# Windowed attention with 64-row matmuls: scores and values cut in row halves, and a new order on every engine

## The chip, the cores and the metric

The kernel runs on one core of one Trainium2 chip. Five engines work side by side, each through its own list of instructions in order: TensorE (PE; its weight loads are shown apart as PEld), VectorE (DVE), ScalarE (ACT), GpSimd (POOL) and SyncE (SP), which here only issues DMAs. They meet at semaphores. The metric is the device time of one execution in microseconds.

## The reference

The input is x, 4 sequences of 1024 positions with 128 numbers each. Two blocks are applied, each with a layer norm before, a layer norm behind and a residual. The first is one causal attention with a relative bias; the change does not touch it. The second is six layers of this (float32 throughout):

```python
def attn_layer(x, Wqkv, qs, ksc, Wo):            # 16 heads of 64, windows of 32 positions
    q, k, v = split(x @ Wqkv, 3)
    q, k = l2norm(q) * qs, l2norm(k) * ksc       # per head
    q = q * cos * scale + rotate_half(q) * sin * scale
    k = k * cos / scale + rotate_half(k) * sin / scale
    # a window of 32 queries sees its own 32 keys and the 32 before
    sim = einsum('bhwie,bhwje->bhwij', bq, bk2) * 8.0
    attn = softmax(where(mask, -max, sim))
    out = einsum('bhwij,bhwje->bhwie', attn, bv2)
    return out @ Wo
for i in range(6):
    x = attn_layer(shift_tokens(x), ...) + x
    x = ffn_layer(shift_tokens(x), ...) + x      # layer norm, W1 (128 to 682), a * gelu(gate), W2
```

## The kernel before

The change lies in the function `layers`, which computes the six layers. The work is cut in tiles of 128 positions: 32 tiles a layer, 192 tiles in all. Each engine has a function per step of a tile, and a `body` that lists, by hand, the steps of one round. `t.back(lag)` picks the tile that a step works on, so that one round works on several tiles that stand at different steps. `straight` writes the rounds out one behind another (192 and `DEEPEST` more). So the order on each engine is fixed by its `body`; a step starts when the engine has come to it and its semaphores allow. Feed-forward steps run once for two tiles (in rounds with `m % 2`).

The steps of a tile:
- `turn_x`, `x_turned`: x is transposed on TensorE and copied by ScalarE.
- `qkv` (L1490), six matmuls of 512 columns into banks 0 and 1 in turn. The four of q and k go through `squared` (ScalarE, L1334), `squares` (VectorE, L1195) and `turned` (VectorE, L1186: the rotation's products); those of v through `v_out` (ScalarE). GpSimd adds the rotation's halves and scales by the norm (`added`, `newton`, `scaled`).
- `turn_q`, `turn_k`: transposes into banks 4 and 5, copied by `q_turned` (L1356, L1357) and `k_turned`.
- `masked` writes the mask into the score banks 2 and 3, and `scores` (L1521) adds the products to it. Four windows, 16 heads: one matmul takes two heads of one window. So that one matmul serves two heads, `q_turned` writes q block-diagonally into `qB`: rows 0 to 63 (the first head's dimensions) fill one 32-column half, rows 64 to 127 the other, and the rest stays zero. Contraction over 128 rows, 64 columns loaded, 64 keys moved; a window's result lies in rows 0 to 63 or 64 to 127. That is 32 matmuls a tile, 16 for each half h of the heads.
- `largest`, `below` (VectorE), `exp` (ScalarE), `summed`, `over_sum`, `normal` (VectorE): the softmax, once per bank.
- `turn_p`, `p_turned` (L1383, L1384): probabilities are transposed and written block-diagonally into `pB`. `values` (L1544) multiplies with v: 128 rows, 64 columns loaded, 64 moved, 32 matmuls a tile.
- `o_out`, `out_proj` (L1552), `with_x`, then the feed-forward: `stats`, `one`, `turn_y`, `y_turned`, `hidden` (L1570), `gelu` (L1407), `gated`, `back_out` (L1580), `next_x`.

ScalarE needs another function table for `gelu` than for `exp` and `guess` (the logarithm and exponential of the inverse norm); `e.preload_act_table_set` loads one, at two fixed places of the `body`, in rounds with `m % 2` (L1423, L1452).

Of the kernel before, what the change touches and what calls it, by code (L numbers as in the profile page):

```python
# [13 lines left out]
P = 128  # L14
# [29 lines left out]
DEEPEST = 7  # L44
# [895 lines left out]
def layers(nc, a, X, X2, ident, x2_d):  # L940

    with Part(nc, "la") as t:
# [17 lines left out]
        qB, kT = t.sb("qB", [P, H // 2, WPT, 2, WIN]), t.sb("kT", [P, H // 2, WIN + RING_V * P])  # L960
        rmax, rs, rc = (t.sb(n, [P, 2, 8]) for n in ("rmax", "rs", "rc"))
        pr, pB = t.sb("pr", [P, 2, 512]), t.sb("pB", [P, H // 2, 4, 2, WIN])
# [27 lines left out]
        TURNED_Q, TURNED_K, TURNED_P, OUT = (4, 5), (5, 4), (5, 4), (5, 4)  # L990
        N_IN, SET = 7, 7
# [40 lines left out]
        def zeros(e, i):  # L1032
# [7 lines left out]
            elif i <= 4:  # L1040
                half = slice((i - 3) * H // 4, (i - 2) * H // 4)
                e.memset(kT[:, half, :].rearrange("p a b -> p (a b)"), 0.0).then_inc(s_set, 1)
            elif i == 5:
                e.memset(qB[:].rearrange("p a b c d -> p (a b c d)"), 0.0).then_inc(s_set, 1)
            elif i == 6:
                e.memset(pB[:].rearrange("p a b c d -> p (a b c d)"), 0.0).then_inc(s_set, 1)
# [9 lines left out]
        def _(e):  # L1056
# [27 lines left out]
            def body(t):  # L1084
                for n, m in t.back(4):
                    w1_in(n, m)
                    next_layer(n, m)
                for n, m in t.back(3):
                    y_shifted(n, m)
                for n, m in t.back(0):  # L1090
                    v_shifted(n, m)
            straight(e, body, TILES, TB, DEEPEST)
# [4 lines left out]
        def _(e):  # L1097
# [56 lines left out]
            def body(t):  # L1154
                for n, m in t.back(3):
                    added(n, m, 1)
                for n, m in t.back(4):
                    carried(n, m)
                for n, m in t.back(0):
                    table(n, m)  # L1160
                for n, m in t.back(6):
                    root(n, m)
                for n, m in t.back(3):
                    newton(n, m)
                    scaled(n, m, 0)
# [3 lines left out]
                for n, m in t.back(7):  # L1169
                    with_b2(n, m)  # L1170
# [3 lines left out]
        def _(e):  # L1174
# [87 lines left out]
            def body(t):  # L1262
                for n, m in t.back(1):
                    squares(n, m, 1)
                for n, m in t.back(3):
                    largest(n, m, 0)
                for n, m in t.back(5):
                    mean_over(n, m)
                for n, m in t.back(3):
                    below(n, m, 0)  # L1270
                for n, m in t.back(1):
                    turned(n, m, 2)
                for n, m in t.back(3):
                    largest(n, m, 1)
                    below(n, m, 1)
                    summed(n, m, 0)
                for n, m in t.back(1):
                    turned(n, m, 3)
                for n, m in t.back(3):
                    summed(n, m, 1)  # L1280
                    over_sum(n, m, 0)
                for n, m in t.back(1):
                    squares(n, m, 2)
# [3 lines left out]
                for n, m in t.back(3):  # L1287
                    over_sum(n, m, 1)
                for n, m in t.back(4):
                    with_x(n, m)  # L1290
                for n, m in t.back(3):
                    normal(n, m, 0)
                for n, m in t.back(1):
                    squares(n, m, 3)
                for n, m in t.back(3):
                    normal(n, m, 1)
                for n, m in t.back(1):
                    clipped(n, m)
                for n, m in t.back(5):
                    if m % 2:  # L1300
                        gated(n, m, 1)
                for n, m in t.back(0):
                    turned(n, m, 0)
                    squares(n, m, 0)
                for n, m in t.back(6):
# [510 lines left out]
```

## Time and profile before

| | us |
|---|---|
| median of three runs | 4056.57 (4056.13 to 4060.2) |
| the profiled execution | 4059.29 |
| its span in the trace | 4057.3 |
| first attention and its output, about | 0 to 945 |
| the six layers, about | 945 to 4025 |

The span is what lies between the first and the last instruction of the trace; the profiled execution's own time is 2 us more. "Busy" is the time in which an engine had an instruction under way. Instructions of ScalarE, VectorE and TensorE are pipelined: the next starts before the last has ended, so what one costs in a row is read from start to start, and not from its duration. A float32 matmul that is no transpose leaves two records of TensorE, each with its weight load; a transpose leaves one.

### The profile page before, as it was taken

Reading aid. Unit: us, or ns where it says so; the run is one execution under the profiler, and the core shown is the slowest. Engines: PE = TensorE matmul, PEld = TensorE weight load, DVE = VectorE, ACT = ScalarE, POOL = GpSimd, SP = SyncE. Lnnn points to the kernel's source line nnn. Section 1 sums busy time; section 2 is a strip of 40 time slices with the busy share of each in tenths; the row PEclk is TensorE's granted clock in tenths of the full one; section 3 lists DMA queues with packets and bytes.
Section 4 is the critical chain, followed back from the end, with each engine's and each line's share of the span. In section 5 each row is a group of like instructions: output and inputs, shape, how many; then the busy total and the mean of one; then the engine's idle time right before and its main releaser. Section 6 shows DMA issues by size and latency. Waiting matters only on the chain. (4 is left out here: it accounts for less than half of the span.)

```text
span 4057.3 us, 122291 instructions
## 1 busy us (share of the span) xinstructions
PE 3896.8 (96%) x43124; PEld 2851.0 (70%) x43124; DVE 3473.4 (86%) x8234; ACT 3727.0 (92%) x7250; POOL 2329.7 (57%) x2687
## 2 busy tenths in 40 slices
PE   4999999997999999999999999999999999999995
PEld 2555555554777777777777777777777777777774
DVE  4888888867888888888888888888888888888884
ACT  4888988867999999999999999999999999999995
POOL 4000000017777777777777777777777777777773
PEclk7899999988999999999999999999999999999997
DMA  6777877741111111111111111111111111111111
GB/s 185 240 248 237 249 242 242 244 151 47 40 45 44 49 45 40 45 44 49 45 40 45 45 49 44 40 45 44 50 45 40 45 46 48 44 40 45 48 47 54
DMA packets 249788, 348.35 MB, mean 86 GB/s; under 512 B 45104, under 2 KB 206364, under 8 KB 249116
## 3 DMA queue, kind: packets, MB, share of 16 engines
q1 hardware_dynamic: 249244, 340.94, 28.1%
q8 instruction: 360, 5.90, 0.6%
q14 instruction: 184, 1.51, 0.1%
HBM read 151.07 MB, written 82.85 MB: 58 GB/s over the span
## 5 line engine op out<-in xcount | busy, mean ns | idle before, releaser
L1490 PE MATMUL la_ps<-la_Wqkv,la_xsT 128*128 128x512 f32 x2304 | 1174.3, 603 | 6.2 <-DVE X L1186 6.2
L1186 DVE TENSOR_TENSOR X<-la_ps,la_tab 128x1024 f32<-128x1024 f32 x768 | 938.0, 1221 | 102.5 <-ACT la_sq L1334 96.2
L1116 POOL TENSOR_TENSOR la_rt<-X 128x512 f32<-128x512 f32 x384 | 496.1, 1292 | 586.9 <-PE la_ps L1505 435.2
L1133 POOL TENSOR_TENSOR la_rt<-la_rt,la_rn 128x1024 f32<-128x1024 f32 x384 | 722.5, 1902 | 29.8 <-POOL la_rn L1128 3.5
L1195 DVE TENSOR_REDUCE la_ssum<-la_sq 128x8 f32<-128x512 f32 x768 | 510.9, 665 | 0.0
L1334 ACT ACTIVATE la_sq<-la_ps 128x512 f32<-128x512 f32 x768 | 464.8, 605 | 35.6 <-PE la_ps L1490 30.9
L1117 POOL TENSOR_TENSOR la_rt<-X 128x512 f32<-128x512 f32 x384 | 495.8, 1291 | 0.0
L1521 PEld LDWEIGHTS la_ps<-la_kT,la_qB 128*64 128x64 f32 x12288 | 390.4, 138 | 85.1 <-issue 73.7
L1490 PEld LDWEIGHTS la_ps<-la_Wqkv,la_xsT 128*128 128x128 f32 x2304 | 362.6, 191 | 120.9 <-issue 75.2
L532 POOL COPY at_vh<-V 128x64 f32 (+1 forms) x64 | 15.2, 241 | 748.6 <-PE at_ps L743 748.5
L1521 PE MATMUL la_ps<-la_kT,la_qB 128*64 128x64 f32 x12288 | 432.9, 223 | 0.0
L645 ACT ACTIVATE at_probs<-at_ps,at_mn 128x128 f32<-128x128 f32 (+7 forms) x512 | 372.0, 746 | 64.2 <-DVE at_mn L561 52.1
L723 PEld LDWEIGHTS at_ps<-ident,at_probs 128*128 128x128 f32 x2304 | 263.9, 144 | 166.0 <-issue 76.8
L1544 PE MATMUL la_ps<-la_pB,la_vs 128*64 128x64 f32 x6144 | 379.4, 222 | 0.9 <-ACT la_pB L1384 0.8
L1544 PE MATMUL la_ps<-la_pB,la_v 128*64 128x64 f32 x6144 | 379.2, 222 | 0.0
L1552 PE MATMUL la_ps<-la_Wo,la_oT 128*128 128x128 f32 x3072 | 375.9, 276 | 0.8 <-ACT la_ynT L1400 0.8
L1552 PEld LDWEIGHTS la_ps<-la_Wo,la_oT 128*128 128x128 f32 x3072 | 367.1, 192 | 5.9 <-ACT la_ynT L1400 1.0
L723 PE MATMUL at_ps<-ident,at_probs 128*128 128x128 f32 x2304 | 360.5, 280 | 2.3 <-ACT at_pT L652 1.2
L1208 DVE TENSOR_REDUCE la_rmax<-la_ps 128x8 f32<-128x512 f32 x384 | 262.4, 683 | 79.9 <-PE la_ps L1521 79.8
L1544 PEld LDWEIGHTS la_ps<-la_pB,la_vs 128*64 128x64 f32 x6144 | 312.7, 138 | 1.3 <-ACT la_pB L1384 1.1
L1544 PEld LDWEIGHTS la_ps<-la_pB,la_v 128*64 128x64 f32 x6144 | 312.7, 138 | 0.0
L1570 PE MATMUL la_ps<-la_ynT,la_W 128*128 128x256 f32 (+1 forms) x1152 | 299.3, 383 | 5.0 <-DVE la_gT L1252 3.7
(205 smaller groups left out, 8868.3 us busy)
## 6 DMA issues: line engine op xcount, KB each, us to landing
at_band<-skew_scratch SPq DMA_DIRECT2D x64, 1536.0 KB, 7.3
la_vs<-la_v SPq DMA_DIRECT2D x192, 384.0 KB, 3.5
skew_scratch<-at_R SPq DMA_DIRECT2D x64, 1024.0 KB, 9.5
la_vs<-la_v SPq DMA_DIRECT2D x192, 128.0 KB, 3.4
la_Wqkv<-in_wqkv SPq DMA_DIRECT2D x28, 384.0 KB, 5.2
at_qh<-qt_scratch SPq DMA_DIRECT2D x64, 144.0 KB
at_kh<-kt_scratch SPq DMA_DIRECT2D x64, 144.0 KB
la_W<-in_L_ffn_W SPq DMA_DIRECT2D x24, 341.0 KB, 5.0
```

The source lines that it names most:

```text
L645: e.activation(probs[u][:, m % 2, i % G, 0:w], logits(i)[:, 0:w], ACT.Exp, bias=mn[:, i:i + 1], scale=-1.0).then_inc(p_ev.sem, 1)
L723: mm = e.transpose(ps[:, T_BANKS[jj % 2], i % G * P:(i % G + 1) * P], probs[u][:, m % 2, i % G, j * P:(j + 1) * P], ident[:])
L1116: e.tensor_tensor(dst[:, :, 0, :], c[:, :, 0, :], s[:, :, 1, :], ALU.add)
L1117: e.tensor_tensor(dst[:, :, 1, :], c[:, :, 1, :], s[:, :, 0, :], ALU.add).then_inc(ad_ev.sem, 1)
L1133: e.tensor_tensor(heads(rt, w), heads(rt, w), wide(rn[:, w * H:(w + 1) * H], D), ALU.mult)\
L1186: e.tensor_tensor(dst.rearrange("p f (h d) -> p f h d", d=D), ps[:, c % 2, :].rearrange("p (h d) -> p h d", d=D).unsqueeze(1).to_broadcast ...
L1195: e.tensor_reduce(ssum[:, c * 8:(c + 1) * 8], sq[:, c % 2, :].rearrange("p (h d) -> p h d", d=D), AX.X, ALU.add).then_inc(ss_ev.sem, 1)
L1334: e.activation(sq[:, c % 2, :], ps[:, c % 2, :], ACT.Square).then_inc(sq_ev.sem, 1)
L1490: e.matmul(ps[:, c % 2, :], xsT[:, m * P:(m + 1) * P], Wqkv[:, ds(layer(n) % 2, 1), c * 512:(c + 1) * 512], start=True, stop=True)\
L1521: mm = e.matmul(bank[g * D:(g + 1) * D, col:col + D], qB[:, 4 * h + j, w, :, :], kT[:, 4 * h + j, at:at + 2 * WIN], start=False, stop=True ...
L1544: mm = e.matmul(to[:, :, g, :], keys[:, head:head + D], pB[:, pair, 2 * g + par, :, :], start=True, stop=True, skip_group_check=True)
L1552: mm = e.matmul(ps[:, BANK_Y, 0:E], oT[:, j, :], Wo[:, ds(layer(n) % 2, 1), j, :], start=(j == 0), stop=(j == 7))
```

## The change

In scores, a matmul now takes one head: contraction over that head's 64 rows, 32 columns loaded (one window's queries), 64 keys moved. The head's parity decides the row half, and each row half writes its own bank (`BANK_S + par`). In values, a matmul takes 64 keys as its rows, loads 64 columns of v and moves 32 columns of probabilities; the window pair's half decides the row half and the bank (`OUT[wl]`). Each becomes 64 matmuls a tile, and both halves of a tile are now done in one call. Since nothing is block-diagonal any more, `q_turned` and `p_turned` are plain copies of 128 rows, two a tile each, and the two zero fills of `qB` and `pB` are gone. The table is loaded where the order asks for it (`table_of`), not at fixed places. The bodies of all engines and of the queue are in another order, with other lags.

```diff
-DEEPEST = 7
+DEEPEST = 8
-        qB, kT = t.sb("qB", [P, H // 2, WPT, 2, WIN]), ...
+        qT, kT = t.sb("qT", [P, H // 2, P]), ...
-        pr, pB = t.sb("pr", [P, 2, 512]), t.sb("pB", [P, H // 2, 4, 2, WIN])
+        pr, pT = t.sb("pr", [P, 2, 512]), t.sb("pT", [P, H // 2, P])
-        TURNED_Q, TURNED_K, TURNED_P, OUT = (4, 5), (5, 4), (5, 4), (5, 4)
+        TURNED_Q, TURNED_K, TURNED_P, OUT = (4, 5), (4, 5), (4, 5), (4, 5)
...
+            def table_of(name):
+                if loaded[-1:] != [name]:
+                    e.preload_act_table_set(name)
+                    loaded.append(name)
             def guess(n, m):
+                table_of(LN_AND_EXP)
...
             def q_turned(n, m, u):
-                e.wait_ge(S_mm.sem, S_mm.v(n - 1, u + 1))
-                e.activation(qB[0:D, 4 * u:4 * u + 4, :, 0, :], src[0:D], ACT.Copy)
-                e.activation(qB[D:P, 4 * u:4 * u + 4, :, 1, :], src[D:P], ACT.Copy).then_inc(Tq_ev.sem, 1)
+                e.wait_ge(S_mm.sem, S_mm.v(n - 1))
+                e.activation(qT[:, 4 * u:4 * u + 4, :], ps[:, TURNED_Q[u], :]..., ACT.Copy).then_inc(Tq_ev.sem, 1)
             def exp(n, m, h):
+                table_of(LN_AND_EXP)
             def p_turned(n, m, h):
-                e.wait_ge(pv_mm.sem, pv_mm.v(n - 1, h + 1))
-                e.activation(pB[0:D, ...], src[0:D], ACT.Copy)
-                e.activation(pB[D:P, ...], src[D:P], ACT.Copy).then_inc(pt_ev.sem, 1)
+                e.wait_ge(pv_mm.sem, pv_mm.v(n - 1))
+                e.activation(pT[:, 4 * h:4 * h + 4, :], ps[:, TURNED_P[h], :]..., ACT.Copy).then_inc(pt_ev.sem, 1)
             def gelu(n, m, j):
+                table_of(GELU)
...
-            def scores(n, m, h):
+            def scores(n, m):
-                for j in range(4):
+                for c in range(4):
                     for wl in range(2):
-                        for g in range(2):
-                            w, col = g + 2 * wl, j * P + wl * D
-                            mm = e.matmul(bank[g * D:(g + 1) * D, col:col + D], qB[:, 4 * h + j, w, :, :],
-                                          kT[:, 4 * h + j, at:at + 2 * WIN], start=False, stop=True, ...)
-                mm.then_inc(S_mm.sem, 1)
+                        for jj in range(2):
+                            for g in range(2):
+                                to = slice((2 * g + jj) * WIN, (2 * g + jj + 1) * WIN)
+                                for par in range(2):
+                                    of = slice(par * D, (par + 1) * D)
+                                    mm = e.matmul(ps[to, BANK_S + par, col:col + D], qT[of, 2 * c + jj, w * WIN:(w + 1) * WIN],
+                                                  kT[of, 2 * c + jj, at:at + 2 * WIN], start=False, stop=True, ...)
+                mm.then_inc(S_mm.sem, 2)
...
-            def values(n, m, h):
+            def values(n, m):
-                            mm = e.matmul(to[:, :, g, :], keys[:, head:head + D], pB[:, pair, 2 * g + par, :, :], ...)
+                            for wl in range(2):
+                                of = slice(wl * D, (wl + 1) * D)
+                                mm = e.matmul(ps[rows, OUT[wl], to:to + WIN], keys[of, head:head + D],
+                                              pT[of, 4 * par + c, at:at + WIN], ...)
```

Of the order, two places matter to what follows. The first is TensorE's list around scores and values, in a round in which a `back_out` stands. Before (L1521 scores of one half, L1544 values of one half; the row pairs of L1544 go on eight times for each half):

```order
L1490 MATMUL la_ps<-la_Wqkv,la_xsT 128x512
L1580 MATMUL la_ps<-la_W,la_gT 128x128 x6
L1521 MATMUL la_ps<-la_kT,la_qB 64x64 x16
L1544 MATMUL la_ps<-la_pB,la_vs 64x2x32 x2
L1544 MATMUL la_ps<-la_pB,la_v 64x2x32 x2
```

Now (L1517 scores, L1542 values, L1550 `out_proj`, L1525 `turn_p`, L1473 `turn_x`, L1483 `qkv`, L1578 `back_out`):

```order
L1550 MATMUL la_ps<-la_Wo,la_oT 128x128 x8
L1525 MATMUL la_ps<-ident,la_pr 128x128 x4
L1483 MATMUL la_ps<-la_Wqkv,la_xsT 128x512
L1473 MATMUL la_ps<-ident,X 128x128
L1517 MATMUL la_ps<-la_kT,la_qT 32x64 x64
L1525 MATMUL la_ps<-ident,la_pr 128x128 x4
L1483 MATMUL la_ps<-la_Wqkv,la_xsT 128x512
L1578 MATMUL la_ps<-la_W,la_gT 128x128 x6
L1542 MATMUL la_ps<-la_pT,la_vs 64x32 x4
L1542 MATMUL la_ps<-la_pT,la_v 64x32 x4
```

Before, scores and values stood in one block of four pieces; now other passes stand between all scores and all values of a round, and the transposes of the probabilities are split around the scores.

The second place is ScalarE's list where a table is loaded. Before, one load of the logarithm and exponential table (L1423) in every second round, behind the last `gelu` (L1407), with the block-diagonal copies (L1383, L1384) beside it:

```order
L1407 ACTIVATE la_gl<-la_ps,la_b 85x256
L1383 ACTIVATE la_pB<-la_ps 64x16x32
L1384 ACTIVATE la_pB<-la_ps 64x16x32
L1423 ACT_TABLE_LOAD
L1347 ACTIVATE la_lns<-la_hs 128x32
L1349 ACTIVATE la_r<-la_lns 128x32
L1372 ACTIVATE la_ps<-la_mask 128x512
```

Now, from `guess` (L1349, L1351) over the `gelu` (L1408) to the next round's first `exp` (L1378):

```order
L1349 ACTIVATE la_lns<-la_hs 128x32
L1351 ACTIVATE la_r<-la_lns 128x32
L1372 ACTIVATE la_ps<-la_mask 128x512
L1342 ACT_TABLE_LOAD
L1408 ACTIVATE la_gl<-la_ps,la_b 85x256
L1328 ACTIVATE la_sq<-la_ps 128x512
L1383 ACTIVATE la_pT<-la_ps 128x512 x2
L1322 ACTIVATE la_xsT<-la_ps 64x128
L1323 ACTIVATE la_xsT<-la_ps 64x128
L1328 ACTIVATE la_sq<-la_ps 128x512
L1342 ACT_TABLE_LOAD
L1378 ACTIVATE la_ps<-la_ps 128x512
```

Two table loads now stand in every round, where two stood in every second one (380 in ScalarE's list against 194), and a pair of 64-row copies has become one 128-row copy (here `x2` are the two halves).

## Rows read from the trace of the kernel before

**Rows 1.** The profile's page: busy time of each engine, and TensorE's granted clock in 40 slices

```profile
PE 3896.8 (96%) x43124; PEld 2851.0 (70%) x43124; DVE 3473.4 (86%) x8234; ACT 3727.0 (92%) x7250; POOL 2329.7 (57%) x2687
...
PEclk7899999988999999999999999999999999999997
```

**Rows 2.** Busy time of each engine and granted clock, one millisecond of layers

```profile
2000.00:3000.00 1000.00, 1000.00 (x12243) 774.78 (x12243) 889.05 (x1767) 972.55 (x1928) 728.04 (x828) 1.00 0.16 45
```

**Rows 3.** Timeline of TensorE, two tiles: start, duration, engine, line, operation, count

```profile
2498.80 0.27 PE L1480 MATMUL la_ps<-ident,X 128*128 128x128 f32 x1
...
2499.79 1.02 PE L1490 MATMUL la_ps<-la_Wqkv,la_xsT 128*128 128x512 f32 x2
2500.74 1.15 PE L1521 MATMUL la_ps<-la_kT,la_qB 128*64 128x64 f32 x32
2501.72 0.29 PE L1544 MATMUL la_ps<-la_pB,la_vs 128*64 128x64 f32 x4
...
2502.66 1.10 PE L1521 MATMUL la_ps<-la_kT,la_qB 128*64 128x64 f32 x32
...
2504.62 1.12 PE L1490 MATMUL la_ps<-la_Wqkv,la_xsT 128*128 128x512 f32 x2
2505.59 0.27 PE L1558 MATMUL la_ps<-ident,la_yn 128*128 128x128 f32 x1
2505.70 1.02 PE L1490 MATMUL la_ps<-la_Wqkv,la_xsT 128*128 128x512 f32 x2
2506.56 1.04 PE L1498 MATMUL la_ps<-ident,la_rt 128*128 128x128 f32 x8
...
2514.40 0.27 PE L1480 MATMUL la_ps<-ident,X 128*128 128x128 f32 x1
...
2530.46 0.27 PE L1480 MATMUL la_ps<-ident,X 128*128 128x128 f32 x1
```

**Rows 4.** Timeline of ScalarE in the same tile

```profile
2507.01 0.62 ACT L1377 ACTIVATE la_ps<-la_ps 128x512 f32<-128x512 f32 x1
2507.52 0.62 ACT L1341 ACTIVATE la_v<-la_ps 128x512 f32<-128x512 f32 x1
2508.16 1.28 ACT L1452 ACT_TABLE_LOAD   x1
...
2509.82 0.58 ACT L1356 ACTIVATE la_qB<-la_ps 64x512 f32<-64x512 f32 x1
2510.41 0.59 ACT L1357 ACTIVATE la_qB<-la_ps 64x512 f32<-64x512 f32 x1
```

**Rows 5.** Groups by line and shape, 2000 to 3000: busy, mean ns, idle before

```profile
L1186 DVE TENSOR_TENSOR X<-la_ps,la_tab 128x1024 f32<-128x1024 f32 x253 | 309.0, 1221 | 29.5 <-ACT la_sq L1334 27.6
...
L1212 DVE TENSOR_TENSOR la_ps<-la_ps,la_rmax 128x512 f32<-128x512 f32 x126 | 88.1, 699 | 2.2
...
L1452 ACT ACT_TABLE_LOAD x32 | 41.1, 1283 | 0.6
```

**Rows 6.** Groups by line and shape, TensorE's weight loads, whole span

```profile
L1521 PEld LDWEIGHTS la_ps<-la_kT,la_qB 128*64 128x64 f32 x12288 | 390.4, 138 | 85.1 <-issue 73.7
L1552 PEld LDWEIGHTS la_ps<-la_Wo,la_oT 128*128 128x128 f32 x3072 | 367.1, 192 | 5.9 <-ACT la_ynT L1400 1.0
...
L756 PEld LDWEIGHTS at_ps<-at_sel,at_part 64*128 64x128 f32 x64 | 9.4, 184 | 0.9
```

**Rows 7.** Timeline of TensorE, first attention: 18 columns moved, 128 loaded

```profile
339.17 1.04 PE L756 MATMUL at_ps<-at_sel,at_part 128*128 128x18 f32 x8
340.05 0.74 PE L723 MATMUL at_ps<-ident,at_probs 128*128 128x128 f32 x5
```

**Rows 8.** Timeline, first attention: four matmuls in four 32-column tiles

```profile
654.20 1.06 PE L743 MATMUL at_ps<-at_pT,at_vh 128*32 128x512 f32 x8
...
654.20 0.16 PEld L743 LDWEIGHTS at_ps<-at_pT,at_vh 128*32 128x32 f32 x8 [0.17 <-issue]
...
655.20 0.28 PE L702 MATMUL at_ps<-at_relD,at_qh 72*128 72x256 bf16 x1
```

## What the change will do: the prediction, made before the result was known

> **What bounds the kernel now.** I read the page first: TensorE has the largest busy share, ScalarE is next, and the granted clock is near its full level (2.4 GHz) once the layers run [rows 1]. One millisecond of layers then says more than the mean: the clock is at 1.00, TensorE is busy for all of it, ScalarE for 972.6 us, VectorE for 889.1, GpSimd for 728 [rows 2]. A busy TensorE may still be waiting, so I went to its timeline and read from start to start. Two tiles run from 2498.80 over 2514.40 to 2530.46: 15.60 and 16.06 us, 15.83 in the mean [rows 3]; 192 of them are 3039 of the 3080 us that the layers last. Inside, a q, k or v pass of 512 columns takes 0.86 us where a plain pass follows (2505.70 to 2506.56) [rows 3], and nothing idles between the pieces. So TensorE's own work is the bound, and a gain has to come out of its list. Per tile (15.83 us of a millisecond) ScalarE is busy 15.40 us, VectorE 14.07, GpSimd 11.5: ScalarE would be the bound if TensorE had 0.4 us less to do.
>
> **What scores and values cost TensorE now.** From the pass before them to the pass behind them it is 2505.59 - 2499.79 = 5.80 us; less two passes of 0.86, scores and values cost 4.08 us a tile [rows 3]. Of this, 0.09 and 0.11 are the two passes' excess over 0.86: the price of going from 128-column work to 64-column work and back. Thirty-two records of values last from 2501.72 to 2502.66, 29.4 ns each; as the records go in turn to two column halves, a half gets one per 58.8 ns. A record of 512 columns takes 430 ns, so 64 columns are 54: the halves work at the same time and lose some 5 ns a record.
>
> **What they cost afterwards.** Each step has 64 matmuls, 128 records. A record in one part of the array can't be shorter than the moving of its columns, nor than the loading of its weights. The loading is seen alone where only 18 columns move: eight records with 128 columns loaded take 0.88 us, 110 ns each [rows 7], so 64 columns load in 55 ns and 32 in 28. Half the rows save nothing: 184 ns lasts a load of 64 rows and 128 columns, 192 one of 128 rows, against 138 for 64 columns [rows 6].
> - Scores: eight parts (two row halves, four column quarters), each moves 64 columns and loads 32. Sixteen rounds of 58.8 ns: 0.94 us instead of 1.88.
> - Values: four parts, each moves 32 columns (27 ns) but loads 64 (55 ns, 59 with the loss). Thirty-two rounds: 1.88 us, as before. Halving the moved columns buys nothing while the load is the longer.
> - Crossings: other passes now stand between scores and values, so four instead of two, 0.40 us.
>
> Together 3.22 us instead of 4.08: TensorE needs 14.97 us a tile, 0.86 less. This rests on the parts working at the same time. For four column parts the trace shows it: eight records of 512 columns take 1.00 us, where eight such records in a row take 3.44, and the eight loads start within 0.16 - 0.11 = 0.05 us (the last lasts 0.11), 7 ns apart [rows 8]. At 7 ns, eight records are handed out in 56 ns, just inside a round. For two row halves no row of this kernel shows anything. The bounds: if a record costs the 29.4 ns from start to start that it costs now, both steps take 3.76 us, 7.9 with the crossings; if values' load were half as long and all eight parts were free of loss, 0.9 each. I take 0.94 and 1.88, since the nearest rows are those of the column parts.
>
> The Trainium skill, "TensorE: Matmul & The Clock Gate" (Part 3), says that matmuls in different row groups run concurrently, at 3.07 times the speed for four of them with 512 columns; no run here shows it yet. The Trainium skill, "TensorEngine Tiling (Array Packing)" (Instruction Overhead), speaks against the change: a matmul has some 60 cycles of overhead, so a tiling factor should not be taken from a dimension that is already small; 60 cycles at 2.4 GHz on each of 256 records would be, estimated from that page, 6.4 us a tile and with the crossings 2.7 more than the 4.08 of now. The trace agrees only within one part: loads in four parts start 7 ns apart [rows 8]. The rule stands as a rival below.
>
> **ScalarE.** A block-diagonal piece of 64 rows starts 0.59 us after the one before it [rows 4], and 128 rows of the same length start 0.51 apart (2507.01 to 2507.52) [rows 4]. Eight pieces (4.7 us) become four copies (2.0 to 2.4): 2.3 to 2.7 us less. Table loads go from one a tile to two, 1.28 us more [rows 4, 5]. ScalarE comes to 14.0 to 14.4 us a tile, below TensorE by 0.6 to 1.0.
>
> **VectorE, GpSimd, the queue.** VectorE's list has the same operations in another order, 14.07 us. GpSimd too (11.5); where its passes moved, 3.4 us a tile of slack cover them. The queue's steps change places (the shift of rows by one now comes ahead of that of v, the W1 load last); the v shift is wanted rounds later, the row shift behind five passes of VectorE. The two zero fills that go ran on GpSimd ahead of the layers, beside other work: nothing. One lag more lengthens the tail by a part of a round, the fuller front rounds give it back: nothing, or 15 us either way.
>
> **What is late next.** With both halves of the scores in one call, one loop gets longer: scores, the maxima and differences of both banks, exponentials, sums, normalization, then the next tile's rotation product, which frees the bank for the pass that stands ahead of the next scores. On VectorE that is eight softmax passes and two sums of squares of at most 0.70 us, two products of 1.22 [rows 5], about 9.4, and an estimated 1.5 for small operations; on TensorE a pass of 0.86, a feed-forward piece of 0.87 in every second round, the scores with their crossing, 1.04. That is 12.8 to 13.7 us, 1.2 to 2.1 short of 14.97, with some ten handoffs in it. A second one, in rounds with a `gelu`: ScalarE loads the table and waits for `hidden` before it squares the next part, 1.28 + 0.5. Three engines at 94% and more, and loops that nearly fill the round, will not fit without loss; before, TensorE's list held some 0.15 us of it. I put 0.2 us on top: 15.17 a tile.
>
> **The sum.** 15.83 - 15.17 = 0.66 us on 192 tiles, 127 us. Against the profiled execution (4059.3, with 2.0 outside the span) that is 3932. The median of the three runs lies 2.7 lower, so I predict 3930 us, 3.1% less. The likeliest case alone reaches from 3890 (no loss) to 3990 (0.5 us of loss).
>
> **Rivals.**
> - Row halves take turns (0.14). Scores' records then stay at two rounds for eight, 1.88, and values' at 3.76; with the crossings 6.04, 1.96 more than now, +376 us: 4435. If only the loads take turns, scores stay near 1.0 and values double: 5.16, +207 us, 4265. It decides from the point where scores, values and crossings together exceed 4.08 us. For it: no row shows two row halves at work. Against: four column parts overlap in loads and in moves.
> - Records can't be handed out that fast (0.07). At 29.4 ns each, 7.9 us: +3.8 a tile, 4790. At 14 ns, both steps take 1.8 to 1.9 and it ends within 20 us of now. Against it: 7 ns in a row of eight [rows 8]; for it: eight are not 128. (By the 60 cycles of the Trainium skill, "TensorEngine Tiling (Array Packing)", Instruction Overhead, it would be +2.7 a tile, near 4580.)
> - The gain is given back to waits (0.15). The new order has ScalarE wait for `gelu`'s matmul with the next square behind it, and VectorE for both halves of the scores. At 15.5 to 15.85 a tile: 3995 to 4063.
> - Better than forecast (0.09): half the rows make a load shorter or let it overlap further, values fall to 1.4 or less, and VectorE and ScalarE bound at 14.3 to 14.5: 3765 to 3805.
>
> **How the numbers follow.** The forecast has 0.55. Faster by over 0.2% (8 us; a smaller difference can hardly be told from none here): 0.55 + 0.09 + 0.08 of the waits, 0.72. Within: 0.05 of the waits and 0.02 of the slow hand-out, 0.07. Slower: 0.14 + 0.05 + 0.02, 0.21. The range 3800 to 4095 takes in the forecast, nearly all of the waits and the upper edge of the better case; the slower cases lie outside.
>
> **What would show it.** TensorE's `turn_x` once per 15.2 us; 64 matmuls of scores within 1.0 us, of values within 1.9, each with about 0.1 on either side; ScalarE 14.0 to 14.4 us busy a tile, four loads a pair of tiles. Values at 3.7, or scores at 1.9, are the first rival; evenly spaced records in both the second; gaps in TensorE's list, with `largest` or `squared` waited for, the third. A tile of over 15.5 or under 14.8 us makes the forecast wrong, whatever the cause.

## The result, and the profile after

The changed kernel takes 4157.09 us (median of 4 runs, 4150.84 to 4167.62), the kernel before in the same session 4056.35 (4053.6 to 4060.2): ratio 1.0248, interval 1.0234 to 1.0261. It is 2.5% slower; 3930 us and 3.1% faster were predicted, and the time lies outside the range.

First what answers to [rows 1]: the busy times of the page, and the row of the DMA queue that brings instructions, of the changed kernel.

```profile
PE 3896.6 (94%) x67700; PEld 2751.5 (66%) x67700; DVE 3762.5 (90%) x8234; ACT 3496.6 (84%) x6668; POOL 2323.5 (56%) x2685
q8 instruction: 551, 9.03, 0.9%
```

The same queue row of the kernel before:

```profile
q8 instruction: 360, 5.90, 0.6%
```

TensorE has more than half as many instructions again, and so have the packets that bring them. Then the millisecond of layers that answers to [rows 2] (busy us of each engine with its instructions, granted clock, DMA share, GB/s):

```profile
2000.00:3000.00 1000.00, 965.88 (x19630) 716.08 (x19629) 953.34 (x1708) 867.07 (x1675) 703.01 (x801) 1.00 0.16 45
```

TensorE, busy for all of the millisecond before, now idles for 34 us of it. ScalarE fell from 972.55 to 867.07, as meant. VectorE rose from 889.05 to 953.34, though it does less work in a millisecond (1708 instructions, not 1767). From the 20th to the 170th `turn_x` a tile takes 16.38 us, before 15.83: 0.55 on 192 tiles are 105 us, nearly all of the difference of the spans (108.3).

TensorE's timeline over one tile and a part of the next answers to [rows 3] (start, us, matmuls in x; L1517 scores, L1542 values):

```profile
2509.02 0.27 PE L1473 MATMUL la_ps<-ident,X 128*128 128x128 f32 x1
2509.13 1.03 PE L1568 MATMUL la_ps<-la_ynT,la_W 128*128 128x256 f32 x4
2510.09 1.48 PE L1517 MATMUL la_ps<-la_kT,la_qT 64*32 64x64 f32 x128
2511.50 0.66 PE L1525 MATMUL la_ps<-ident,la_pr 128*128 128x128 f32 x4
2511.99 1.02 PE L1483 MATMUL la_ps<-la_Wqkv,la_xsT 128*128 128x512 f32 x2
2512.85 1.03 PE L1568 MATMUL la_ps<-la_ynT,la_W 128*128 128x256 f32 x4
...
2515.87 1.98 PE L1483 MATMUL la_ps<-la_Wqkv,la_xsT 128*128 128x512 f32 x4
2517.69 1.03 PE L1568 MATMUL la_ps<-la_ynT,la_W 128*85 128x256 f32 x4
...
2525.21 0.27 PE L1473 MATMUL la_ps<-ident,X 128*128 128x128 f32 x1
2525.41 1.41 PE L1517 MATMUL la_ps<-la_kT,la_qT 64*32 64x64 f32 x112
2527.94 0.35 PE L1517 MATMUL la_ps<-la_kT,la_qT 64*32 64x64 f32 x16 [1.11 <-issue]
2528.23 0.64 PE L1525 MATMUL la_ps<-ident,la_pr 128*128 128x128 f32 x4
```

Read from start to start. The 128 records of scores take 2511.50 - 2510.09 = 1.41 us; 0.94 was predicted, 1.88 it was. Values begin at 2513.81 and the next pass at 2515.87. In the next tile scores stop after 112 records and go on 1.11 us later, in the middle of a loop in which no semaphore is waited for. The groups of TensorE between 1000 and 4000 us show how often (last column: idle us ahead of them, and what ended it):

```profile
L1542 PE MATMUL la_ps<-la_pT,la_vs 64*64 64x32 f32 x11712 | 363.9, 220 | 13.7 <-issue 13.5
L1542 PE MATMUL la_ps<-la_pT,la_v 64*64 64x32 f32 x11712 | 362.9, 219 | 24.7 <-issue 24.7
L1517 PE MATMUL la_ps<-la_kT,la_qT 64*32 64x64 f32 x23458 | 289.1, 225 | 38.1 <-issue 38.1
```

That is 76 us idle inside the two steps in 183 tiles. Read between the starts of records that stand over 150 ns apart, it is 94 us, 0.51 a tile, in 84 stalls. (A stall here is a stop of TensorE inside one of the two steps while it waits for no semaphore.) The kernel before has none: its one gap in either step, 0.99 us over the whole span, ends a wait for a copy of ScalarE.

```profile
L1521 PE MATMUL la_ps<-la_kT,la_qB 128*64 128x64 f32 x12288 | 432.9, 223 | 0.0
L1544 PE MATMUL la_ps<-la_pB,la_vs 128*64 128x64 f32 x6144 | 379.4, 222 | 0.9 <-ACT la_pB L1384 0.8
```

Of VectorE, two groups between 2000 and 3000 us, in the changed kernel (busy us, mean ns):

```profile
L1242 DVE SCALAR_TENSOR_TENSOR la_nmr<-la_ln_stats 128x1 f32<-128x1 f32 x61 | 90.3, 1481 | 0.0
L1199 DVE TENSOR_SCALAR la_hs<-la_ssum 128x32 f32<-128x32 f32 x61 | 31.4, 515 | 0.0
```

and the same operations before:

```profile
L1244 DVE SCALAR_TENSOR_TENSOR la_nmr<-la_ln_stats 128x1 f32<-128x1 f32 x63 | 9.4, 150 | 0.0
L1201 DVE TENSOR_SCALAR la_hs<-la_ssum 128x32 f32<-128x32 f32 x63 | 10.8, 171 | 0.0
```

An operation on one number per partition (`mean_over`) went from 150 to 1481 ns, `clipped` from 171 to 515. What stands beside it, on the timelines of VectorE and GpSimd:

```profile
2516.44 1.53 DVE L1242 SCALAR_TENSOR_TENSOR la_nmr<-la_ln_stats 128x1 f32<-128x1 f32 x1
```

```profile
2516.06 1.90 POOL L1130 TENSOR_TENSOR la_rt<-la_rt,la_rn 128x1024 f32<-128x1024 f32 x1
```

`mean_over` ends at 2517.97, just as the `scaled` pass of GpSimd ends (2517.96); over all 61 of that millisecond the two ends lie 14 ns apart in the median. The wait is no gap on VectorE: it lies in the duration. The sums over squares (L1193), also from SBUF to SBUF, keep their 673 ns (670 alone, 675 beside `scaled`). The Trainium skill, "SBUF — State Buffer" (Who interferes with whom), says that VectorE and GpSimd share one pair of ports, taken as a lock for a whole instruction: by instructions with two SBUF inputs and by `tensor_scalar` in a two-port mode, never by `tensor_reduce`. The trace agrees with all three.

What that costs TensorE stands among its waits for VectorE between 2000 and 3000 us (us in total, times, longest): for `with_x` (L1229) ahead of `turn_x`, and for the rotation's product (L1184), which frees the bank for `qkv`. The kernel before has neither in that stretch.

```profile
PEld la_ps L1473 <- DVE la_Y L1229: 16.8, 33, 0.8
PEld la_ps L1483 <- DVE X L1184: 8.1, 14, 0.6
```

ScalarE came out as worked out, against [rows 4, 5]: two table loads a tile, plain copies, 14.2 us a tile.

```profile
L1342 ACT ACT_TABLE_LOAD x122 | 156.5, 1283 | 2.2
L1383 ACT ACTIVATE la_pT<-la_ps 128x512 f32<-128x512 f32 x121 | 72.1, 596 | 44.9 <-PE la_ps L1525 44.9
```

### The profile page after: what moved, and what is told of

Its sections match the earlier page's. It is cut to its first block and busy times, and to the rows that moved or that the text cites. A ratio compares the mean times of both kernels' runs of the same rounds, so it can differ in the third digit from the quotient of the medians.

```text
span 4165.6 us, 170451 instructions
## 1 busy us (share of the span) xinstructions
PE 3896.6 (94%) x67700; PEld 2751.5 (66%) x67700; DVE 3762.5 (90%) x8234; ACT 3496.6 (84%) x6668; POOL 2323.5 (56%) x2685
## 3 DMA queue, kind: packets, MB, share of 16 engines
q8 instruction: 551, 9.03, 0.9%
## 5 line engine op out<-in xcount | busy, mean ns | idle before, releaser
L1483 PE MATMUL la_ps<-la_Wqkv,la_xsT 128*128 128x512 f32 x2304 | 1174.9, 610 | 32.0 <-DVE X L1184 23.3
L1184 DVE TENSOR_TENSOR X<-la_ps,la_tab 128x1024 f32<-128x1024 f32 x768 | 937.0, 1220 | 68.3 <-POOL la_rt L1114 45.1
L1130 POOL TENSOR_TENSOR la_rt<-la_rt,la_rn 128x1024 f32<-128x1024 f32 x384 | 731.3, 1904 | 29.3 <-POOL la_rn L1125 2.6
L1483 PEld LDWEIGHTS la_ps<-la_Wqkv,la_xsT 128*128 128x128 f32 x2304 | 364.9, 191 | 218.2 <-issue 154.1
L1193 DVE TENSOR_REDUCE la_ssum<-la_sq 128x8 f32<-128x512 f32 x768 | 501.9, 673 | 0.0
L1328 ACT ACTIVATE la_sq<-la_ps 128x512 f32<-128x512 f32 x768 | 440.1, 603 | 21.0 <-PE la_ps L1483 16.4
L1542 PE MATMUL la_ps<-la_pT,la_v 64*64 64x32 f32 x12288 | 380.7, 219 | 24.7 <-issue 24.7
L1542 PE MATMUL la_ps<-la_pT,la_vs 64*64 64x32 f32 x12288 | 382.1, 220 | 16.2 <-issue 15.8
L1550 PE MATMUL la_ps<-la_Wo,la_oT 128*128 128x128 f32 x3072 | 375.5, 275 | 1.1 <-ACT la_ynT L1400 1.1
L1542 PEld LDWEIGHTS la_ps<-la_pT,la_vs 64*64 64x64 f32 x12288 | 332.6, 134 | 63.3 <-issue 48.5
L135 POOL TENSOR_TENSOR la_ln_stats<-la_ln_stats,la_ln_power 128x1 f32<-128x1 f32 x192 | 105.7, 551 | 463.6 <-DVE la_ln_stats L130 463.6
L1550 PEld LDWEIGHTS la_ps<-la_Wo,la_oT 128*128 128x128 f32 x3072 | 358.9, 192 | 1.5 <-ACT la_ynT L1400 1.5
L1542 PEld LDWEIGHTS la_ps<-la_pT,la_v 64*64 64x64 f32 x12288 | 334.7, 135 | 23.0 <-issue 23.0
L1383 ACT ACTIVATE la_pT<-la_ps 128x512 f32<-128x512 f32 x384 | 228.7, 596 | 144.4 <-PE la_ps L1525 144.4
L1517 PEld LDWEIGHTS la_ps<-la_kT,la_qT 64*32 64x32 f32 x24576 | 267.3, 105 | 119.8 <-issue 119.7
```

What stands on the lines that cost most here:

```text
L1130: e.tensor_tensor(heads(rt, w), heads(rt, w), wide(rn[:, w * H:(w + 1) * H], D), ALU.mult)\
L1184: e.tensor_tensor(dst.rearrange("p f (h d) -> p f h d", d=D), ps[:, c % 2, :].rearrange("p (h d) -> p h d", d=D).unsqueeze(1).to_broadcast ...
L1193: e.tensor_reduce(ssum[:, c * 8:(c + 1) * 8], sq[:, c % 2, :].rearrange("p (h d) -> p h d", d=D), AX.X, ALU.add).then_inc(ss_ev.sem, 1)
L1328: e.activation(sq[:, c % 2, :], ps[:, c % 2, :], ACT.Square).then_inc(sq_ev.sem, 1)
L1483: e.matmul(ps[:, c % 2, :], xsT[:, m * P:(m + 1) * P], Wqkv[:, ds(layer(n) % 2, 1), c * 512:(c + 1) * 512], start=True, stop=True)\
L1542: mm = e.matmul(ps[rows, OUT[wl], to:to + WIN], keys[of, head:head + D], pT[of, 4 * par + c, at:at + WIN], start=True, stop=True, skip_gro ...
```

## The experiments

Two theories stood after this profile. **V**: VectorE binds, since its small operations wait for GpSimd. **S**: TensorE binds, since scores are longer than thought and instructions don't come fast enough. Tiles are read from the 20th to the 170th `turn_x`.

**e1_pool**: GpSimd's two `scaled` passes of a tile stand together.

```diff
                     scaled(n, m, 0)
+                    scaled(n, m, 1)
                 for n, m in t.back(6):
                     root(n, m)
...
-                for n, m in t.back(3):
-                    scaled(n, m, 1)
```

> The changed kernel with one edit on GpSimd: both scaled passes stand together ahead of root, so that GpSimd should have nothing under way when VectorE comes to mean_over. Theory V (VectorE binds: its small operations on SBUF last as long as the GpSimd pass beside them, mean_over 1.48 us instead of 0.15): mean_over falls to under 0.3 us, VectorE needs 1.3 us a tile less, the tile falls from 16.37 us to where TensorE with its gaps stands, about 16.0: 4085 us (4060 to 4110). Theory S (TensorE binds: scores take 1.41 us instead of 0.94, and gaps inside scores and values, in which no semaphore is waited for, cost 0.5 us a tile): mean_over falls as well, but the time stays within 15 us of 4157, and the gaps stay at some 94 us in 3000.

4095.84 us (1.0091 of before, 1.0075 to 1.0106): 61 us of the 101 come back. The groups of `clipped` and `mean_over`:

```profile
L1198 DVE TENSOR_SCALAR la_hs<-la_ssum 128x32 f32<-128x32 f32 x63 | 38.5, 611 | 0.0
L1241 DVE SCALAR_TENSOR_TENSOR la_nmr<-la_ln_stats 128x1 f32<-128x1 f32 x63 | 9.4, 149 | 0.0
```

`mean_over` meets no `scaled` any more and takes 149 ns; the tile falls to 16.01 us, where TensorE with its stalls was expected. `clipped` still waits for GpSimd (611 ns). Of TensorE's two waits one is gone, and the other is this:

```profile
PEld la_ps L1472 <- DVE la_Y L1228: 8.7, 32, 0.6
```

V holds for 0.37 us a tile, of which these waits are some 0.27, and only for that: 61 of the 76 us of idle time inside scores and values stay.

**e2_values128**: values as in the kernel before, on block-diagonal probabilities.

```diff
-                            for wl in range(2):
-                                of = slice(wl * D, (wl + 1) * D)
-                                mm = e.matmul(ps[rows, OUT[wl], to:to + WIN], keys[of, head:head + D],
-                                              pT[of, 4 * par + c, at:at + WIN], ...)
+                            mm = e.matmul(to[:, :, g, :], keys[:, head:head + D], pB[:, 4 * par + c, 2 * g + jj, :, :], ...)
```

> The changed kernel with values as before: 32 matmuls of 128 rows on block-diagonal probabilities, 64 matmuls fewer on TensorE a tile, four pieces on ScalarE instead of two copies (some 1.2 us a tile more, to 15.4). Values should last 1.9 us as they do now. Theory S (instructions can't be supplied to TensorE fast enough in the two bursts of 256): the gaps inside values go, those inside scores stay or shrink, 0.25 to 0.5 us a tile less: 4060 to 4110 us. Theory V (VectorE binds): within 15 us of 4157, or slower, if ScalarE's further 1.2 us a tile come into the loop.

4132.62 us (1.0188; 1.0174 to 1.0202), 24 less than the changed kernel; the tile 16.22. Values have no stall any more, scores keep 31 us. Without stalls values take 2.02 us from their start to that of the next pass, against 2.00 with row halves: the prediction's figure for values (no gain) holds; that the loads are the reason is not shown by itself. The gain lies between the two theories, 24 us where V allowed 15 and S asked for 47; VectorE is still late (953 of 1000 us busy).

**e3_both**: both edits.

> Both edits of the two others: the scaled passes together on GpSimd, values with 32 matmuls of 128 rows. If V and S each hold one part, the gains add up: TensorE's list without gaps is 15.5 us a tile, ScalarE 15.4, VectorE 14.0: 15.6 to 15.8 a tile, 4010 to 4050 us, a little below the kernel before. By V alone it equals e1_pool within 10 us, by S alone it equals e2_values128 within 10 us.

4058.45 us (1.0003; 0.9994 to 1.0012): the kernel before, to within what can be told, and 8 us above the expected range. 99 us come back where the single edits give 61 and 24, so the two losses stood partly behind each other. The stretch from 2000 to 3000 us:

```profile
2000.00:3000.00 1000.00, 988.53 (x16326) 739.59 (x16323) 943.09 (x1773) 960.18 (x1868) 727.10 (x831) 1.00 0.16 46
```

TensorE is again the bound. So taking away these two losses takes away the whole slowdown, but the gain of 3.1% is still missing: scores still stall for 32 us between 1000 and 4000, and TensorE's list is shorter by much less than predicted, as added up below.

**e4_forms**: the order, lags and table loads of the kernel before; only the forms of scores and values and the plain copies are new. `scores(n, m)` stands where its first half stood, `values(n, m)` right behind, where its second half stood.

```diff
-                    scores(n, m, 0)
+                    scores(n, m)
...
-                    values(n, m, 0)
-                for n, m in t.back(4):
-                    scores(n, m, 1)
...
-                    values(n, m, 1)
+                    values(n, m)
```

> The kernel before with its own order on every engine, its fixed table loads and its lags; only scores and values (64 matmuls of 64 rows each, one call for a tile) and the plain copies on ScalarE are those of the change. Theory S: TensorE saves 0.47 us a tile on scores (1.41 for 1.88) and loses 0.5 to gaps in the bursts, so the time is within 25 us of the kernel before, 4056. Theory V: the forms alone bring what TensorE saves, 0.47 us on 192 tiles, about 3965 us, and the loss sits in the order. The prediction's own sum for the forms alone (scores 0.94, no gaps, ScalarE below TensorE): 15.83 - 0.94 a tile, 3875 us.

4756.68 us (1.1734; 1.1713 to 1.1756): every expectation missed. A tile takes 19.46 us, 3.63 more than before. TensorE's timeline shows a part of it:

```profile
2496.79 1.47 PE L1517 MATMUL la_ps<-la_kT,la_qT 64*32 64x64 f32 x128 [0.54 <-ACT la_ps L1366]
...
2498.62 0.31 PE L1542 MATMUL la_ps<-la_pT,la_v 64*64 64x32 f32 x4
2500.44 0.25 PE L1542 MATMUL la_ps<-la_pT,la_v 64*64 64x32 f32 x2 [1.51 <-issue]
```

With the 512 instructions of both steps in one burst, 152 of the 154 tiles between 1000 and 4000 us stall in values, once each and for 1.6 us. TensorE idles for 122 of 1000 us here and its granted clock is 0.93 in that stretch, so this is not a clean measure of the forms; why the rest of this order does not bear a whole score step (its first records wait 0.54 us for a copy of k) I have not taken apart.

**e5_half_keys**: scores move 32 keys, not 64; the products with the 32 keys ahead of a window are left out.

```diff
-  e.matmul(ps[to, BANK_S + par, col:col + D], ..., kT[of, 2 * c + jj, at:at + 2 * WIN], ...)
+  e.matmul(ps[to, BANK_S + par, col + WIN:col + D], ..., kT[of, 2 * c + jj, at + WIN:at + 2 * WIN], ...)
```

> The changed kernel, but each matmul of scores moves 32 keys instead of 64: the products of a window with the 32 keys before it are left out, so that the mask alone stands there. Read from it: the 128 records of scores that take 1.41 us now. If TensorE's eight parts are the limit (moving 64 columns, 54 ns, or the loads), half the moved columns shorten the step, to 1.0 us or less. If records can't be handed out faster than one in 11 ns, it stays at 1.41. Time of the whole kernel: 4157 if it stays, down to 4090 if not.

**e11_half_both**: 16 queries loaded as well, not 32.

```diff
-  to = slice((2 * g + jj) * WIN, (2 * g + jj + 1) * WIN)
+  to = slice((2 * g + jj) * WIN, (2 * g + jj) * WIN + WIN // 2)
-  qT[of, 2 * c + jj, w * WIN:(w + 1) * WIN]
+  qT[of, 2 * c + jj, w * WIN:w * WIN + WIN // 2]
```

> The changed kernel with 16 queries loaded and 32 keys moved in each matmul of scores, instead of 32 and 64: half the queries' products and those with the keys before the window are left out. With 32 keys and all queries the 128 records took 1.10 us from the first to the last where a hidden stands ahead, 1.27 with 64 keys. If what is left is the hand-out of records (one in 8.6 ns), it stays at 1.10; if the loads, it falls towards half.

Where a `hidden` stands ahead, the 128 records take, from the first start to the last (medians of tiles without a stall): 1.27 us in the changed kernel, 1.10 with half the keys, 1.10 with half of both. Where a `turn_x` stands ahead: 1.33, 1.25, 1.22. With half the columns loaded and half moved the records still take 1.1 to 1.2 us, where sixteen rounds were to take 0.94 with all of it; so most of the step is the hand-out: some 10 ns a record, and 9 where the array has little to do. The first 32 records mostly start 7 ns apart, as the eight of [rows 8] did; behind them stands a pause of some 0.1 us, and then mostly two records come in 17 ns, in all three kernels. Eight records were too few to show it. A fixed cost of each record in its own part would be another reading (a round of eight takes some 80 ns); against it, a part takes a record of values every 59 ns.

Neither kernel got faster (4206.05 us, 1.0353 of before, 1.0335 to 1.0372; 4211.51 us, one run), though 4157 at most was expected of e5_half_keys: the idle time inside scores rose from 38.1 to 56.5 us. A burst that is used up faster waits more; the rest of the 49 us I have not taken apart.

**e6_split**: e1_pool with both bursts cut in halves.

```diff
+                    turn_p(n, m, 1)
+                for n, m in t.back(4):
+                    scores(n, m, 1)          # second half
...
                     qkv(n, m, 4)
+                for n, m in t.back(5):
+                    values(n, m, 1)          # second half
```

> e1_pool with the two bursts cut in halves: the second half of scores stands behind the second turn_p, the second half of values behind qkv 4; the same 128 matmuls a tile. Theory burst (256 instructions of a burst are used up faster than the next 16 KB come in): the gaps inside scores and values, 75 us between 1000 and 4000 us in e1_pool, fall below 15; four more crossings of 0.1 us take back up to 0.4 a tile: 4050 to 4110 us. Rival, number (what counts is how many instructions a tile has): gaps stay near 75 us, the crossings come on top: 4130 to 4175.

4219.49 us (1.0389; 1.0375 to 1.0404), above both ranges. In values, cut by a `qkv` of 0.86 us, the stalls went from 39 us to none; in scores, cut by a `turn_p` of 0.5 us, they stayed (21.6, then 31.0).

```profile
L1542 PE MATMUL la_ps<-la_pT,la_v 64*64 64x32 f32 x11520 | 360.1, 219 | 0.0
L1516 PE MATMUL la_ps<-la_kT,la_qT 64*32 64x64 f32 x23104 | 317.6, 224 | 31.0 <-issue 31.0
```

And the cuts cost more than thought, as the tile of 16.66 us says (16.01 in e1_pool). From start to start, a `hidden` takes 957 ns ahead of these steps, 863 elsewhere; a `qkv` behind them 962 instead of 861; and the step's own last record runs 149 ns to the next start, where records of values come 15 apart. A pair of crossings costs 0.33 us, and the prediction had 0.20. Two pairs less the stalls that went leave some 0.15 us a tile of this run unexplained. The Trainium skill, "TensorEngine Tiling (Array Packing)" (Key Properties), has it that a change of the tiling mode drains the engine; the trace agrees, with 0.33 us for there and back.

**e7_clip** and **e8_clip_split**: e3_both with `clipped` on GpSimd; then also with scores cut in halves, as in e6_split.

```diff
 # GpSimd
                     added(n, m, 0)
+                    clipped(n, m)
                     added(n, m, 1)
```

> e3_both, with clipped (1.05 us there on VectorE, 0.17 in the kernel before) done by GpSimd between its first and second added. VectorE has 1.0 us a tile less to do. If TensorE alone bounds e3_both (busy for 989 of 1000 us), the time stays within 8 us of 4058. If VectorE's 0.94 still costs part of it: 4020 to 4045.

> e7_clip with scores cut in halves, the second behind the second turn_p. By burst the 38 us of gaps inside scores (0.2 us a tile) go and two crossings of 0.1 us come: within 20 us of e7_clip, and under 4050 only if a crossing costs less than 0.1 here. By number the gaps stay: 30 to 45 us above e7_clip.

e7_clip: 4068.55 us (1.0013; 1.0004 to 1.0022; the kernel before took 4062.74 in that session). VectorE falls from 943 to 889 us in a millisecond, and the tile stays (15.82, was 15.81): in e3_both TensorE alone bounds. e8_clip_split: 4113.97 us (1.0130; 1.0115 to 1.0146), the tile 16.06: one more pair of crossings, 0.24 dearer on balance, while the idle time inside scores fell only from 31.6 to 23.1 us. The range of the theory burst was missed, since the crossing was still taken at 0.1; the other was missed by less than 1 us. So cutting a burst by a short `turn_p` is no cure.

**Where the stalls come from.** I counted TensorE's instructions in the traces (loads, matmuls, semaphore instructions) from the first on. In e3_both a tile has some 542, and scores are 256 of them. Each of the 28 stalls inside scores, over the whole kernel, lies at the same count modulo 256 (193, by where the trace begins, or the one behind it), and so do those of the changed kernel and of e4_forms. The instruction queue moves packets of 16,384 bytes. The changed kernel's TensorE has 141,040 instructions, and 551 packets (9.03 MB) hold 256 for each, of 64 bytes; in the kernel before 92,296 go with 360. In e3_both a tile stalls in scores just where a block of 256 ends behind 224 or more instructions of the burst: 28 tiles of 192, and no other. Where it ends behind fewer (216 is the highest), nothing is seen. In e4_forms, with 512 instructions in a row, every burst holds such an end.

The start and end of each packet are in the traces too, and they show what TensorE waits for. In the twelve traces with the new scores, 694 stalls of 0.3 us or more lie inside scores or values. Each ends 1.14 to 1.65 us (median 1.40) after the end of a packet, and, counted in order, packets and blocks go one for one, at the same offset in all 694. In e4_forms the packet that a stall waits for starts 0.98 us (median) after TensorE entered the block before, takes 1.0, and the new block begins 1.41 later: 3.4 us in all, while 256 short instructions are used up in 1.8. The difference is the stall of 1.6 us. So a block's end costs nothing unless a long run of short instructions lies ahead of it; then the next block is not there. The packet's start varies (in the stalls of e3_both mostly 1.0 to 2.5 us after the entry), so no count of instructions alone is the limit: the changed kernel also stalls behind 208 and 209, and e1_pool does not in every tile that ends a block behind 224. Why a packet starts sooner or later, I have not settled. The Trainium skill, "Advanced Engine Details and Errata" (ISA Cache), speaks of lines of 16 KB, 256 instructions, and of only two of them, beside 128 KB for TensorE; the counts agree with the size, and packets that start only when the block before is under way speak for two.

So the tiles that stall in e3_both can be named before its next change is run.

**e9_late**: e3_both, and in those 28 tiles the second half of scores stands behind `turn_p` and a `qkv`. **e10_wrong_tiles**: the same, on the 27 tiles four further on.

```diff
+            LATE = (0, 9, 18, 26, 27, 35, 43, 52, 60, 61, 69, 77, ...)
...
-                    scores(n, m)
+                    scores(n, m, (0, 1) if n in LATE else (0, 1, 2, 3))
...
                     qkv(n, m, 3)
+                for n, m in t.back(4):
+                    if n in LATE:
+                        scores(n, m, (2, 3))
```

> e3_both, but in 28 of the 192 tiles the second half of scores stands behind turn_p 1 and qkv 3. They are the tiles whose burst of 256 instructions holds an end of a block of 256 at its 225th instruction or later, counted in the trace of e3_both; in that trace just these 28 tiles stall in scores, always at the same count modulo 256. Theory block (TensorE's instructions come in blocks of 256, and one used up too fast leaves it waiting for the next): the stalls go, 38 us between 1000 and 4000, for 28 more pairs of crossings of 0.33 us, 9 us: 4020 to 4035 us, less than the kernel before. If the stalls have another cause that goes with these tiles' place (a wait, the layer's start), they stay: 4058 to 4070.

> The same edit on as many tiles that do not stall, each four tiles behind one that does. Theory block: the 27 stalls of e3_both stay where they were, the 27 more pairs of crossings cost 9 us: 4060 to 4072. If splitting bursts helps by lowering the mean rate, the stalls fall here as well: under 4050.

e9_late: 4035.99 us (0.9945; 0.9932 to 0.9959), 0.55% below the kernel before, the fastest of all, and 1 us above the expected range. e10_wrong_tiles: 4066.45 us (1.0025; 1.0015 to 1.0034), in its range: 8 us above e3_both for 27 more pairs of crossings, which at 0.33 are 9. The same tile in e3_both and in e9_late (L1519 and L1522 are scores):

```profile
2721.58 0.27 PE L1475 MATMUL la_ps<-ident,X 128*128 128x128 f32 x1
2721.78 1.54 PE L1519 MATMUL la_ps<-la_kT,la_qT 64*32 64x64 f32 x127
2724.93 0.24 PE L1519 MATMUL la_ps<-la_kT,la_qT 64*32 64x64 f32 x1 [1.61 <-issue]
2725.16 0.63 PE L1527 MATMUL la_ps<-ident,la_pr 128*128 128x128 f32 x4
```

```profile
2711.48 0.27 PE L1475 MATMUL la_ps<-ident,X 128*128 128x128 f32 x1
2711.68 0.86 PE L1522 MATMUL la_ps<-la_kT,la_qT 64*32 64x64 f32 x64
2712.47 0.66 PE L1531 MATMUL la_ps<-ident,la_pr 128*128 128x128 f32 x4
2712.96 1.02 PE L1485 MATMUL la_ps<-la_Wqkv,la_xsT 128*128 128x512 f32 x2
2713.91 0.90 PE L1522 MATMUL la_ps<-la_kT,la_qT 64*32 64x64 f32 x64
2714.74 1.60 PE L1582 MATMUL la_ps<-la_W,la_gT 128*128 128x128 f32 x12
```

Before, 127 records, then 1.61 us of nothing, then one. Now TensorE works on through it. The groups of scores from 1000 to 4000 us, of e3_both, e9_late and e10_wrong_tiles in turn:

```profile
L1519 PE MATMUL la_ps<-la_kT,la_qT 64*32 64x64 f32 x24320 | 295.6, 225 | 32.4 <-issue 32.4
```

```profile
L1522 PE MATMUL la_ps<-la_kT,la_qT 64*32 64x64 f32 x24320 | 296.3, 225 | 6.7 <-issue 6.7
```

```profile
L1522 PE MATMUL la_ps<-la_kT,la_qT 64*32 64x64 f32 x24320 | 300.1, 225 | 32.2 <-issue 32.2
```

The stalls at these block ends go where the right tiles are cut (two of the 28 keep a short one, of 0.3 and 0.5 us), and all 28 stay where others are. But in e9_late five uncut tiles that did not stall in e3_both now do, for 1.0 to 2.0 us, at block ends behind 200 to 216 instructions; there the packet starts 3.0 to 3.8 us after the entry into the block before.

## Why the prediction was wrong

- **TensorE's list is the bound**: right of the kernel before. In the changed one VectorE came up beside it; with its longest wait taken away (e3_both, e7_clip), TensorE bounds again.
- **"Scores: ... Sixteen rounds of 58.8 ns: 0.94 us instead of 1.88"**: this step failed, and it carried the whole gain. The row halves do work at the same time (by turns it would be 1.88), but records come some 10 ns apart (e5_half_keys, e11_half_both). From their start to that of the next pass scores take 1.42 to 1.48 us, 0.5 over the 0.94; 0.13 of it is the exit, which belongs to the crossings below. The rival of the hand-out had the mechanism; its lower price, 14 ns for each record of both steps, was too high for scores, and it had no stalls in it. I set it aside on the eight records of [rows 8], and the first 32 of a burst are handed out as fast as those.
- **Values, 1.88 us as before**: right (2.00, with its exit).
- **Crossings, four at 0.1**: mis-sized. A pair costs 0.33. The rows had it: 4.08 us for two steps that were to take 3.76 leave 0.32 for one pair, of which only 0.20 was charged.
- Together, from start to start: 0.10 and 1.45 for scores, 0.05 on `turn_p`, 0.09 and 2.00 for values, 0.10 behind: 3.79 us, where 3.22 was predicted and 4.08 it was. The list is 0.29 us a tile shorter, not 0.86.
- **Instructions**: no term at all. 128 more instructions a step cost 0.51 us a tile in stalls, more than the 0.29 of the list.
- **VectorE, "the same operations in another order, 14.07 us"; GpSimd's moved passes covered by slack**: failed. The slack was there; but a moved GpSimd pass met `mean_over`, and the wait went into VectorE's durations, 15.6 us busy a tile. It cost 0.37 us a tile (e1_pool), some 0.27 of it in TensorE's waits for `with_x` and for the rotation's bank.
- **ScalarE 14.0 to 14.4 us**: right (14.2). It bought nothing, since ScalarE did not bound.
- Sum: 15.83 - 0.29 + 0.51 + 0.37 = 16.42, measured 16.38. The waits of 0.15 us that the list before had are in the 15.83, so some 0.1 us may be counted doubly.

## What to carry to other kernels

Count instructions, not only array time: a matmul cut in two brings two more loads and matmuls, and 128 small records took no less than 1.1 us here, 9 ns each, with half the columns loaded and half moved. A burst of over 200 short instructions can find the next block of 256 missing; a count of instructions in the trace, with the packets of the instruction queue beside it, names the places, and a `turn_p` and a `qkv` moved in between cured it there, where a `turn_p` alone did not. Before a GpSimd pass is moved, look which small SBUF operations of VectorE it will meet: the loss shows as their duration, not as a gap.

## What the runs showed of the hardware

- TensorE: the first 32 small records of a burst mostly start 7 ns apart; after a pause of some 0.1 us, later ones come mostly two in 17 ns.
- A pair of crossings between full and 64-row passes costs 0.33 us, of which 0.10 lies on the pass ahead, 0.10 on the pass behind, and the rest on the last record.
- Stalls of up to 2.6 us between records, at the end of a block of 256 TensorE instructions: in scores, a burst of 256, 33 of 192 tiles of the changed kernel and 28 of e3_both; in values of the changed kernel 56; with 512 in a row nearly every tile. A stall ends some 1.4 us after the block's packet of 16 KB has ended.
- An operation on 128 numbers lasted 1.48 us instead of 0.15, because GpSimd was in a pass of 1.9 (0.15 again in e1_pool, where that pass stands elsewhere).
